# Stores of the totals issued from ScalarE's queue instead of SyncE's, in the second walk of a graph network

**Trace summary.** The page is one execution under the profiler, slowest core; times in us unless marked ns, Lnnn a source line. Parts: engine busy times, 40 slices in busy tenths (PEclk is TensorE's granted clock), DMA queues, the critical chain, the costliest instruction groups (busy, mean ns, idle before and its releaser), DMA issues. The chain is left out here.

```text
span 4052.2 us, 112775 instructions
## 1 busy us (share of the span) xinstructions
PE 3308.9 (82%) x30227; PEld 3058.4 (75%) x30227; DVE 3124.5 (77%) x9490; ACT 2832.1 (70%) x6989; POOL 2715.2 (67%) x2871
## 2 busy tenths in 40 slices
PE   7777777777888880888888808984999999999998
PEld 5666666666777670888888807874999999999998
DVE  4888888888888888877777776874777777777776
ACT  4777778777778771777777604445777787878776
POOL 1677777777777773677777500776777777777775
PEclk9889999999888885999999959997999999999999
DMA  6444444444444442687878785874333333333332
GB/s 165 135 117 117 120 120 118 118 121 122 119 118 124 119 121 59 156 203 199 201 199 203 184 260 170 249 234 113 76 75 74 74 74 74 74 74 74 74 74 55
DMA packets 607943, 522.77 MB, mean 129 GB/s; under 512 B 336465, under 2 KB 501665, under 8 KB 607833
## 3 DMA queue, kind: packets, MB, share of 16 engines
q1 hardware_dynamic: 471000, 296.84, 26.6%
q0 software_dynamic: 91248, 188.95, 20.3%
q10 hardware_dynamic: 45585, 35.71, 2.8%
HBM read 343.60 MB, written 177.59 MB: 129 GB/s over the span
## 5 line engine op out<-in xcount | busy, mean ns | idle before, releaser
L998 POOL DMA_INDIRECT w_src_row<-node_table,w_at_src x1021 | 967.7, 948 | 329.8 <-issue 293.7
L2704 POOL DMA_INDIRECT edge_room<-h_table,g_at_dst x980 | 938.0, 957 | 319.1 <-issue 268.5
L1832 PE MATMUL w_pw<-w_weighed,w_row_in 128*128 128x224 f32 x3140 | 625.7, 356 | 129.5 <-ACT w_weighed L1799 127.5
L1832 PEld LDWEIGHTS w_pw<-w_weighed,w_row_in 128*128 128x128 f32 x3140 | 585.4, 190 | 169.8 <-issue 163.9
L1528 POOL DMA_INDIRECT w_row_in<-node_table,w_at_late x549 | 526.7, 959 | 248.6 <-issue 148.6
L2843 PE MATMUL g_ps<-edge_room,g_same 128*128 128x129 f32 x3920 | 481.4, 278 | 0.0
L2843 PEld LDWEIGHTS g_ps<-edge_room,g_same 128*128 128x128 f32 x3920 | 454.2, 192 | 0.0
L2939 DVE TENSOR_TENSOR g_pick<-g_sp,node_f 128x1024 bf16<-128x1024 f32 x196 | 239.4, 1222 | 261.8 <-PE g_sp L2807 242.6
L2927 DVE TENSOR_SCALAR g_same<-iota_f,g_lo,g_record 128x256 f32<-128x256 f32 x1176 | 408.5, 414 | 8.9 <-DVE g_lo L2917 8.8
L2855 PE MATMUL g_ps<-edge_room,g_win_same 128*128 128x129 f32 x3136 | 392.8, 278 | 1.8 <-ACT edge_room L2756 1.8
L1170 PE MATMUL w_rec<-w_vals,w_hot_wide 128*128 128x112 f32 x3140 | 386.8, 278 | 0.0
(11 more groups left out here) (325 smaller groups left out, 6367.2 us busy)
## 6 DMA issues: line engine op xcount, KB each, us to landing
gathered<-w_src_row SPq DMA_DIRECT2D x79, 462.0 KB
w_row_in<-gathered SPq DMA_DIRECT2D x79, 462.0 KB
aggT<-w_total SPq DMA_DIRECT2D x157, 224.0 KB
gathered<-w_src_row SPq DMA_DIRECT2D x78, 396.0 KB
w_row_in<-gathered SPq DMA_DIRECT2D x78, 396.0 KB
aggT<-w_zeros ACTq DMA_DIRECT2D x157, 159.5 KB
a_in<-aggT SPq DMA_DIRECT2D x50, 500.0 KB
a_again<-aggT SPq DMA_DIRECT2D x24, 1024.0 KB
```

The source lines that it names most:

```text
L998: pool.indirect_dma_start(src_row[q.h][:, k, :], None, node_table, bass.IndirectOffsetOnAxis(ap=at_src[q.h][:, k:k + 1], axis=0),).then_in ...
L1832: last = nc.tensor.matmul(pw[b % 4][:, :, :], row_in[s][:, b % 2 * TPU + k, 0:F], weighed[b % 4][:, k, :, :], start=(k == 0), stop=(k == T ...
L2704: pool.indirect_dma_start(h_row[r][:, j, 0:F], None, h1_table, bass.IndirectOffsetOnAxis(ap=at_dst[r][:, j:j + 1], axis=0),).then_inc(rows ...
```

**Timings so far.**

| | us |
|---|---|
| median of 3 runs | 4045.23 |
| lowest and highest run | 4040.9 and 4054.46 |
| the profiled execution, its own time | 4053.78 |
| its span in the profile | 4052.2 |
| matmuls of the second walk (L1832), first to last start | 1628.2 to 2328.9 |
| matmuls L1832, busy | 625.7 |

**Reference program.**

```python
transformed = h[src] @ W_conv + b_conv
for i in range(4):                              # four views
    v_rel = velocity_factor * jnp.minimum(dist_norm, v_obs[i])
    gamma = 1.0 / jnp.sqrt(1.0 - v_rel * v_rel)
    aberr = 1.0 / (gamma * (1.0 + v_rel * dir_sum))
    agg = jax.ops.segment_sum(transformed * aberr, dst, num_segments=12500)
    ...                                         # batch norm over the nodes, then a small MLP
```

**Change tried.** ScalarE issues the store of span g - 1 right behind the shift of span g, on its own queue. It first waits until both units of span g - 1 are added and the store of span g - 2 has landed. One store remains behind the last span. SyncE only issues the loads of rows. The order of the stores, their sizes, the four totals and the waits of the shift stay.

```diff
--- before.py
+++ after.py
@@ -1676,7 +1676,6 @@
             with ExitStack() as ctx:
                 ALL = RING
                 AHEAD = 2
-                STORE_LAG = 4
                 put = [tensor(ctx, f"w_put{b}", [P, TPU, WIN]) for b in range(4)]
                 weighed = [tensor(ctx, f"w_weighed{b}", [P, TPU, VIEWS, WIN]) for b in range(4)]
                 total = [tensor(ctx, f"w_total{h}", [P, VIEWS, 2 * SPAN]) for h in range(TOTALS)]
@@ -1690,7 +1689,6 @@
                 unit_added = sem(ctx, "w_unit_added")
                 totals_cleared = sem(ctx, "w_totals_cleared")
                 stored = sem(ctx, "w_stored")
-                store_passed = sem(ctx, "w_store_passed")
                 block = ctx.enter_context(nc.Block())
                 RR = -(-NG // ALL)
                 RLAST = NG - ALL * (RR - 1)
@@ -1703,26 +1701,15 @@
 
                 @block.sync
                 def _(sp):
-                    def store(g, h):
-
-                        base = sp.value_load(span_base[0:1, bass.ds(g, 1)], min_val=0, max_val=N - SPAN)
-                        gate(sp, unit_added, 2 * (g + 1), store_passed)
-                        gate(sp, stored, 16 * g, store_passed)
-                        sp.dma_start(aggT[:, :, bass.ds(base, SPAN)], total[h][:, :, 0:SPAN])\
-                            .then_inc(stored, 16)
-
                     def load(i, spans):
+                        if isinstance(i, int) and i == 0:
+                            return
                         for s in range(spans):
                             g = ALL * i + s
-                            if not (isinstance(i, int) and i == 0):
-                                sp.wait_ge(unit_summed, 2 * (g - ALL + 1))
-                                load_early_rows(sp, g, s)
-                            if not (isinstance(g, int) and g < STORE_LAG):
-                                store(g - STORE_LAG, (s - STORE_LAG) % TOTALS)
+                            sp.wait_ge(unit_summed, 2 * (g - ALL + 1))
+                            load_early_rows(sp, g, s)
 
                     rounds(sp, RR, load, RLAST, ALL)
-                    for g in range(NG - STORE_LAG, NG):
-                        store(g, g % TOTALS)
                     sp.wait_ge(stored, 16 * NG)
 
                 @block.vector
@@ -1803,6 +1790,14 @@
                             if b % 2 == 1:
                                 shift(g, s % TOTALS)
 
+                    def store(g, h):
+
+                        base = act.value_load(span_base[0:1, bass.ds(g, 1)], min_val=0, max_val=N - SPAN)
+                        act.wait_ge(unit_added, 2 * (g + 1))
+                        after(act, stored, 16 * g)
+                        act.dma_start(aggT[:, :, bass.ds(base, SPAN)], total[h][:, :, 0:SPAN])\
+                            .then_inc(stored, 16)
+
                     def shift(g, h):
 
                         step = act.value_load(span_step[0:1, bass.ds(g, 1)], min_val=0, max_val=SPAN)
@@ -1810,12 +1805,15 @@
                         after(act, stored, 16 * (g - TOTALS + 1))
                         nc.scalar.copy(total[h][:, :, 0:SPAN], total[h - 1][:, :, bass.ds(step, SPAN)])\
                             .then_inc(shifted, 1)
+                        if not (isinstance(g, int) and g == 0):
+                            store(g - 1, (h - 1) % TOTALS)
 
                     for g in range(AHEAD):
                         hold_scales(g, g)
                     act.wait_ge(totals_cleared, TOTALS)
                     rounds(act, RR - 1, weigh, ALL, ALL)
                     weigh(RR - 1, RLAST)
+                    store(NG - 1, (NG - 1) % TOTALS)
 
                 @block.tensor
                 def _(pe):
```

**Predicted.** It took the second walk to be bound by stores of the totals, each waiting for the last to land. 4045 + 8 (late issue) + 16 (shared DMA engines) gave about 4069 us; it predicted 4066, range 4015 to 4125.

**After the run.**

| | before | after |
|---|---|---|
| median of 4 runs, us | 4043.39 | 4116.91 |
| lowest and highest | 4040.9, 4054.46 | 4112.19, 4120.4 |
| span of the profiled execution | 4052.2 | 4112.7 |

The account below looks back on a forecast made before the run.

Parts of the forecast that it names:

- The stores go one behind the other and bound the walk: Second walk: each of 157 stores of totals waits for its predecessor's landing, one every 4.50 us; the change keeps this.
- The issue fits into ScalarE's waits, with 8 us lost for stores that ScalarE reaches too late: ScalarE, second walk: issue of 0.58 + 0.03 us fits a mean wait of 1.15 us; late arrivals cost 0.05 us a span.
- Sharing the DMA engines from two queues delays each landing by 0.1 us, 16 us in all: Second walk: row load and store, now on two queues, share DMA engines; the load can push the store's landing back.
- way to the other side: Store without the previous load ahead on its queue lands 0.25 us sooner: 39 us back, 4006 us; faster by over 0.3%: 0.22.
- the sum: Whole kernel: 4045 us before, plus 8 for late issues and 16 for later landings, about 4069 us.

**Why the prediction gave the right direction for the wrong reason.**

**The main cause.** The changed kernel is slower because the new instructions made ScalarE's loop one whose code does not stay loaded. One turn of the loop serves eight spans. It grew from 287 to 351 instructions and began further on in ScalarE's stream, so that it reached a fourth block of 128 instructions. At each of 16 branches back ScalarE then stood still for 3.4 us on average (0.23 us before) while its code came in again in packets of 8 KB. With nothing but 46 increments of an unused semaphore put ahead of that loop, which shift it into three blocks, the changed kernel took 4035.1 us instead of 4116.9. With 66 of them ahead of the unchanged loop, the kernel before took 4071.4 us instead of 4045.4.

The Trainium skill, "Runtime: NRT & Kernel Launch", section Instruction fetch mechanics, says that a taken branch to code outside the block pair at hand forces a load before execution can go on. By that rule the stall of 3.4 us behind the branch is explained, and the trace agrees. The page has blocks of 16 KiB and 256 instructions, while the packets here are of 8 KB and came 128.3 instructions apart when the loop was written out in line. For what is loaded at once the measurement decides: 128 instructions.

**"The stores go one behind the other and bound the walk": right.** Before, 154 of 156 stores were issued within 0.3 us of the landing of the one before. With the change in a loop that stays loaded it was still 112 of 156.

**"The issue fits into ScalarE's waits, with 8 us lost for stores that ScalarE reaches too late": about right.** With the change and its loop's code loaded, the next store was issued 0.29 us behind a landing on average, against 0.22 before. That is 12 us over the walk, and 3 us in the kernel with the turns written out. ScalarE now waited more for VectorE's adds (94.0 us from 1640 to 2330 us) than for landings (28.8 us, against 180.7 before).

**"Sharing the DMA engines from two queues delays each landing by 0.1 us, 16 us in all": the wrong sign.** With the code loaded a store landed 4.14 us behind its issue, against 4.28 before: 0.14 us sooner, 22 us in all. The prediction's way to the other side, 0.25 us sooner and 4006 us, had the sign right and the size too large by nearly two. That the load of rows no longer stands ahead of the store on its queue fits this, but no run isolates it. The two effects together, 12 us lost and 22 gained, are the 10 us by which this kernel (4035.1 us) is faster than the kernel before (4045.4 us); they come from one trace of each.

**The step that failed** is the sum's silent assumption that new instructions cost only their own durations, 0.58 + 0.03 us a store. The sum had no term for the code, and loading the code anew cost 81.8 us: 4035.1 us with the loop shifted, 4116.9 us without. The 24 us that it did add came from a loss of 8 us, measured as 12, and a loss of 16 us, measured as a gain of 22; without the code the change gains 10 us. The forecast of 4066 us (the sum itself gives 4069) lies on the right side of 4045 us by luck, and so does the result of 4116.9 us inside the range of 4015 to 4125.

**Why 3.4 us of standing still cost 4.9 us of the walk a turn.** This is read from the traces, not isolated. The stores now hang on ScalarE: while it waits for code nothing is stored, and the next store came 4.78 us behind the landing of the one before (8.86 us between the two issues instead of 4.4). In the kernel before with its loop shifted, SyncE went on storing and only 1.6 us a turn was lost. TensorE also waited, 4.9 us at one of the 16 places, and then ran at a granted clock of 0.50, the 1.2 GHz level; in the changed kernel the clock was low for 78.5 us in all, and the matmuls of the walk were busy 660.7 us against 630.4 in the kernel whose loop stays loaded. That alone does not make the difference: in the kernel before with its loop shifted TensorE stood still for longer (84.8 us in its 16 gaps of over 3 us, against 61.7 us in the 16 of the changed kernel) and its clock was low for longer (102.4 us), and the loss was 26 us.

**What to carry to other kernels.**

When a change adds instructions to a loop, count the engine's instructions a turn, and look in the trace before and after at the instruction queue and at the first instruction behind each branch back. Here 81 packets of code in 660 us of steady looping, instead of 7, told of a loop that reloads its body. The loss is periodic with the loop, so list the intervals of one instruction instead of reading their mean: one in eight at 8.9 us and the rest at 4.48 us, against 4.50 before, says at once that no cost of each span is to blame. Here the changed kernel gained 82 us by the position of the loop, 43 us by 16 spans a turn instead of 8, and 79 us by no loop at all. The change itself was worth 10 us.

**What the runs showed of the hardware.**

- ScalarE's loops of 287 and 351 instructions stayed loaded when they lay within three blocks of 128 and were loaded anew each turn when they reached a fourth, in four kernels out of four: 287 instructions whose first lay at place 49 of a block and 351 from place 15 stayed (7 packets between 1640 and 2300 us each), 351 from place 97 and 287 from place 115 did not (81 and 86). The places come from the packets seen in the two unshifted kernels. How many blocks are held at a time was not tried by itself, and the same four results would also fit two held blocks of 256, with the places counted 128 further on. The packets tell what is loaded at once, not what is kept.
- In the changed kernel the first packet comes 1.4 to 1.9 us behind the branch and the next instruction starts 2.9 to 3.9 us behind it. In the kernel before with its loop shifted, where a border lies at about the 13th instruction, there was a second gap after the 12th, 2.6 us on average over 16 turns.
- With ScalarE's turns written out in line, 4,074 instructions, 33 packets came between 1640 and 2300 us, with no stall to be seen.
- The profile does not name such a wait. It stood once as "DMA aggT<-w_total" with 5.52 us, elsewhere as "issue" with 5.29 us; the instruction queue and the branch's record told it apart.
